# Graph attention gates and a mixture of experts: two stages run one after the other, or joined slot by slot

## The diff under test

The two stages become one block of 22 slots, all written out without a loop. In slot i the engines do the attention of slot i, the first expert layer of slot i, and the gates, the second layer and the combining of slot i - 2. The gates are computed for four blocks at a time from a small double tile of sums, with the ranking as one comparison of all pairs. PSUM is shared: the spread rows have three accumulators in place of four, and the hidden products and the experts have one each in place of four each. The copy of the gathered rows by ScalarE is gone (three gather tiles in place of two), as is the copy of indices by GpSimd; the spread maxima are summed over their three parts in PSUM. The core of the diff:

```diff
+        NG = 3
+        NX = 4
+        NHB = 3
+        NAS = 3
+        LAST_BLOCKS = -(-LAST_ROWS // P)
+        LAST = NB + 1
...
-        nd_all = sb("nd_all", [P, NBLK, ND])
-            gath = tsb("gath", [P, 2, UT, ROW])
-            held = tsb("held", [P, 2, UT, ROW])
+            gath = tsb("gath", [P, NG, UT, ROW])
-            as_ps = [two.enter_context(nc.psum_tensor(f"as_rows{k}", [P, TRI * P], F32)) for k in range(HEADS)]
-            am_ps = [two.enter_context(nc.psum_tensor(f"am_rows{k}", [P, UT // 2 * PARTS * 2 * HEADS], F32))
+            hidden = tsb("hidden", [P, NHB, NF, BATCH])
+            as_ps = [two.enter_context(nc.psum_tensor(f"as_rows{k}", [P, TRI * P], F32)) for k in range(NAS)]
+            am_ps = two.enter_context(nc.psum_tensor("am_rows", [P, UT, 2 * HEADS], F32))
+            hid_ps = two.enter_context(nc.psum_tensor("hid", [P, BATCH], F32))
+            out_ps = two.enter_context(nc.psum_tensor("experts", [P, EXP, D], F32))
-            hidden = tsb("hidden", [P, 2, NF, BATCH])
-            hid_ps = [three.enter_context(nc.psum_tensor(f"hid{k}", [P, BATCH], F32)) for k in range(NHID)]
-            out_ps = [three.enter_context(nc.psum_tensor(f"experts{k}", [P, EXP, D], F32)) for k in range(NOUT)]
...
+                    if i >= NG:
+                        pool.wait_ge(s_pay, i - NG + 1)
                     for t in range(UT):
+                        n = i * UT + t
                         nc.gpsimd.indirect_dma_start(
-                            gath[:, par, t, :], None, table,
-                            bass.IndirectOffsetOnAxis(ap=source_now[:, par, t:t + 1], axis=0),
-                            bounds_check=N - 1, oob_is_err=False).then_inc(s_gath[par], 16)
-
-                slots(pool, body)
+                            gath[:, i % NG, t, :], None, table,
+                            bass.IndirectOffsetOnAxis(ap=source[:, n:n + 1], axis=0),
+                            bounds_check=N - 1, oob_is_err=False).then_inc(s_gath[i % NG], 16)
...
+                        n = i * MX + tri * HEADS + h
+                        if n >= NAS:
+                            pe.wait_ge(s_mx, n - NAS + 1)
+                        nc.tensor.matmul(as_ps[n % NAS][:, :], part_sel[:, h, :], asT[:, tri * TRI * P:(tri + 1) * TRI * P],
                                          start=True, stop=True).then_inc(s_as, 1)
...
+                def layer1(i, f):
+
+                    n = i * NF + f
+                    if f == 0:
+                        pe.wait_ge(s_y2[i % 2], (i // 2 + 1) * 16)
+                    if n >= 1:
+                        pe.wait_ge(s_gelu, n)
+                    e, k = divmod(f, HALVES)
+                    nc.tensor.matmul(hid_ps[:, 0:cols_of(i)], w1_sb[:, e, k * P:(k + 1) * P], yTu[:, i % 2, 0:cols_of(i)],
+                                     start=True, stop=True).then_inc(s_hid, 1)
+
+                def layer2(i, b):
+
+                    n = i * UB + b
+                    if b == 0:
+                        pe.wait_ge(s_gelu, (i + 1) * NF)
+                    if n >= 1:
+                        pe.wait_ge(s_comb, n)
+                    nc.tensor.matmul(out_ps[:, :, :], onesb[:, :], b2_parts[:, :], start=True, stop=False,
+                                     skip_group_check=True)
+                    for e in range(EXP):
+                        for k in range(HALVES):
+                            mm = nc.tensor.matmul(out_ps[:, e, :], hidden[:, i % NHB, e * HALVES + k, b * P:(b + 1) * P],
+                                                  w2_sb[:, e, k, :], start=False, stop=(k == HALVES - 1),
+                                                  skip_group_check=True)
+                    mm.then_inc(s_ex, 1)
+
+                def body(i):
+                    j = i - 2
+                    blocks = blocks_of(j) if j >= 0 else 0
+                    if i < NB:
+                        layer1(i, 0)
+                    if blocks > 0:
+                        layer2(j, 0)
+                    if i < NB:
+                        turn_as(i, 0)
+                        turn_as(i, 1)
+                        spread_as(i, 0)
+                        spread_as(i, 1)
+                        layer1(i, 1)
+                        turn_as(i, 2)
+                        spread_as(i, 2)
+                        layer1(i, 2)
+                        spread_as(i, 3)
+                    if blocks > 1:
+                        layer2(j, 1)
+                    if i < NB:
+                        turn_hot(i, 0)
+                        spread_as(i, 4)
+                        layer1(i, 3)
+                        spread_as(i, 5)
+                        turn_hot(i, 1)
+                        layer1(i, 4)
+                    if i == NB:
+                        gather_sum(i - 1)
+                    if blocks > 2:
+                        layer2(j, 2)
+                    if i < NB:
+                        spread_as(i, 6)
+                        layer1(i, 5)
+                        spread_as(i, 7)
+                        turn_hot(i, 2)
+                        layer1(i, 6)
+                        if i >= 1:
+                            gather_sum(i - 1)
+                        layer1(i, 7)
+                    if blocks > 3:
+                        layer2(j, 3)
+                    if i < NB:
+                        spread_am(i)
+
+                pe.wait_ge(s_w1, 32)
+                for i in range(LAST + 1):
+                    if i == 2:
+                        pe.wait_ge(s_w2, 16)
+                        pe.wait_ge(s_b2m, 16 * PARTS)
+                    body(i)
...
+                def gelu(i, f):
+                    act.wait_ge(s_hid, i * NF + f + 1)
+                    if f == 0 and i >= NHB:
+                        act.wait_ge(s_ex, (i - NHB + 1) * UB)
+                    e, k = divmod(f, HALVES)
+                    nc.scalar.activation(hidden[:, i % NHB, f, 0:cols_of(i)], hid_ps[:, 0:cols_of(i)], ACT.Gelu,
+                                         bias=b1_sb[:, e, k:k + 1]).then_inc(s_gelu, 1)
+
+                def body(i):
+                    if i >= 2:
+                        deviation(i - 2)
+                    if i < NB:
+                        for k in range(NTP):
+                            mask(i, k)
+                    if 1 <= i <= NB:
+                        weights(i - 1)
+                    if i >= 2:
+                        gates(i - 2)
+                    if i < NB:
+                        gelu(i, 0)
+                        copy_turned(i, 0)
+                        copy_turned(i, 1)
+                        gelu(i, 1)
+                        copy_turned(i, 2)
+                        gelu(i, 2)
+                        copy_hot(i, 0)
+                        gelu(i, 3)
+                        copy_hot(i, 1)
+                        gelu(i, 4)
+                        gelu(i, 5)
+                        copy_hot(i, 2)
+                        gelu(i, 6)
+                        gelu(i, 7)
+
+                act.wait_ge(s_w1, 32)
+                for i in range(LAST + 1):
+                    body(i)
+                    if i == 0:
+                        act.wait_ge(s_b2, 1)
+                        for k in range(PARTS):
+                            act.dma_start(b2_parts[k:k + 1, :], b2_cut[0:1, k, :]).then_inc(s_b2m, 16)
...
+                def logits(i):
+
+                    dve.wait_ge(s_ame, i + 1)
+                    lg = logit[:, 0:UT, :]
+                    link(v.tensor_tensor(lg, gath[:, i % NG, :, HE:HE + HEADS], am_ps[:, :, 0:HEADS], ALU.add))
+                    leaky(lg)
+                    v.tensor_tensor(lg, lg, am_ps[:, :, HEADS:2 * HEADS], ALU.subtract).then_inc(s_log, 1)
...
+                def gate_variance(i):
+                    mine, a = nd[:, i % 2, :, :], agg16[:, :, :]
+                    link(v.tensor_scalar(inv[:, :, :], mine[:, :, HE:ND], 1e-16, None, ALU.add))
+                    link(v.reciprocal(inv[:, :, :], inv[:, :, :]))
+                    link(v.tensor_tensor(a.rearrange(h4, h=HEADS), mine[:, :, 0:HE].rearrange(h4, h=HEADS),
+                                         inv[:, :, :].unsqueeze(3).broadcast_to([P, UB, HEADS, EXP]), ALU.mult))
+                    link(v.tensor_tensor(a, a, row(bg), ALU.add))
+                    link(v.tensor_reduce(col[:, 0, :], a, AX_X, ALU.add))
+                    link(v.scalar_tensor_tensor(out=a, in0=wide(col[:, 0, :]), scalar=-1.0 / HE, in1=a,
+                                                op0=ALU.mult, op1=ALU.add))
+                    link(v.tensor_tensor(sq16[:, :, :], a, a, ALU.mult))
+                    link(v.tensor_reduce(col[:, 1, :], sq16[:, :, :], AX_X, ALU.add))
+                    v.tensor_scalar(col[:, 2, :], col[:, 1, :], 1.0 / HE, LN_EPS, ALU.mult, ALU.add).then_inc(s_sq, 1)
+
+                def gate_ranks(i):
+                    a = agg16[:, :, :]
+                    dve.wait_ge(s_sqd, i + 1)
```

(167 more changed lines are left out.)

526 lines of the change are left out of this document (136 added, 390 removed).

## What the kernel has to compute

```python
x = x + gnn(layernorm(x), item_feat, adj, ...)      # relu(adj @ h + b)
# then, on y = layernorm(x):
h = (y @ W_gat).reshape(M, HEADS, NUM_EXPERTS)      # 4 heads, 4 experts
a_src = (h * att_src).sum(-1); a_dst = (h * att_dst).sum(-1)
e = leaky_relu(a_src[src] + a_dst[dst], 0.2)
ee = exp(e - segment_max(e, dst)[dst])
alpha = ee / (segment_sum(ee, dst)[dst] + 1e-16)
agg = segment_sum(h[src] * alpha[:, :, None], dst).reshape(M, 16) + b_gat
scores = layernorm(agg, ln_gamma, ln_beta).reshape(M, HEADS, NUM_EXPERTS).mean(1)
topk_s, topk_i = top_k(scores, 2); w = softmax(topk_s)
for ei in range(NUM_EXPERTS):
    g = where(topk_i == ei, w, 0).sum(-1)
    out += g[..., None] * (gelu(y @ W1[ei] + b1[ei]) @ W2[ei] + b2[ei])
x = x + out
```

## The kernel as it stood

| | before |
|---|---|
| profiled execution | 3000.41 us |
| span of the profile | 2998.7 us, 36882 instructions |
| TensorE (PE) busy | 2455.1 us (82%) |
| VectorE (DVE) busy | 2324.1 us (78%) |
| GpSimd (POOL) busy | 1049.5 us (35%) |
| ScalarE (ACT) busy | 452.9 us (15%) |

### Profiler output for the unedited kernel

One profiled execution on the slowest core, in us unless ns is written; L12 is line 12 of the kernel. 1 busy time (PEld: TensorE's weight loads), 2 busy tenths in 40 slices (PEclk: granted clock), 3 DMA queues, 4 the chain that ended last, 5 costly groups with the idle time before them and its releaser, 6 DMA issues. The chain is left out here.

```text
span 2998.7 us, 36882 instructions
## 1 busy us (share of the span) xinstructions
PE 2455.1 (82%) x9539; PEld 1289.1 (43%) x9539; DVE 2324.1 (78%) x4204; ACT 452.9 (15%) x714; POOL 1049.5 (35%) x1027
## 2 busy tenths in 40 slices
PE   3698898998888888699999999925665666569998
PEld 3233333343333333366556566812232233236666
DVE  6799998898999999877677777737787787783333
ACT  3000000000000000000000000013232322233332
POOL 4100000000000000377777777467777777700000
PEclk9899999999999999899999999955555555569999
DMA  6999999999999999799899998531111111111111
GB/s 117 214 251 270 255 259 262 257 251 253 245 224 245 236 234 235 156 209 206 186 229 198 198 213 187 114 73 31 31 31 41 31 31 31 19 32 53 52 42 45
DMA packets 872034, 468.29 MB, mean 156 GB/s; under 512 B 83233, under 2 KB 863601, under 8 KB 871362
## 3 DMA queue, kind: packets, MB, share of 16 engines
q1 hardware_dynamic: 434146, 241.47, 36.7%
q10 hardware_dynamic: 406432, 216.32, 32.0%
q0 software_dynamic: 31296, 8.92, 3.2%
HBM read 449.33 MB, written 17.20 MB: 156 GB/s over the span
## 5 line engine op out<-in xcount | busy, mean ns | idle before, releaser
L736 PE MATMUL acc<-turned,h_items 128*128 128x512 f32 (+1 forms) x3120 | 1412.0, 600 | 137.0 <-DVE turned L958 135.5
L736 PEld LDWEIGHTS acc<-turned,h_items 128*128 128x128 f32 x3120 | 581.6, 194 | 858.5 <-issue 577.0
L958 DVE STREAM_TRANSPOSE turned<-raw 128x2048 f32<-128x2048 f32 (+3 forms) x360 | 876.2, 2434 | 53.3 <-DMA raw<-in_adj_dram 46.8
L651 POOL DMA_INDIRECT edge_lists<-pay,slot x480 | 500.1, 1042 | 1181.7 <-DVEq L318 1011.5
L1156 POOL DMA_INDIRECT gath<-node_table,source_now x480 | 495.4, 1032 | 157.6 <-issue 140.2
L1406 DVE CUSTOM_DVE_ANT_0 junk<-as_rows,maskT 128x384 bf16<-128x384 f32 x640 | 312.3, 554 | 22.3 <-PE as_rows L1196 21.4
L1196 PE MATMUL as_rows<-asT,part_sel 12*128 12x384 bf16 x640 | 259.8, 506 | 12.3 <-DVE mx L1406 12.3
L1174 PE MATMUL turned_ps<-identb,as_cut 128*12 128x128 bf16 x480 | 61.1, 308 | 237.8 <-DVE as_cut L1311 215.7
L924 DVE TENSOR_TENSOR hot_lane<-lane_bf,iota_lane 128x1024 bf16<-128x1024 bf16 x184 | 123.9, 673 | 169.0 <-PE hist_ps L698 168.8
L1670 DVE SCALAR_TENSOR_TENSOR x1u<-experts,gate_now,x1u 128x128 f32<-128x128 f32 x316 | 110.5, 350 | 183.3 <-PE experts L1561 174.9
L698 PE MATMUL hist_ps<-hot_blk,hot_lane 128*128 128x80 bf16 x1472 | 240.6, 328 | 0.0
(11 more groups left out here) (245 smaller groups left out, 1726.3 us busy)
## 6 DMA issues: line engine op xcount, KB each, us to landing
raw<-in_adj_dram SPq DMA_DIRECT2D x456, 256.0 KB
raw<-in_adj_dram ACTq DMA_DIRECT2D x456, 256.0 KB
raw<-in_adj_dram ACTq DMA_DIRECT2D x228, 320.0 KB
raw<-in_adj_dram SPq DMA_DIRECT2D x228, 320.0 KB
lane_bc<-edge_lanes SPq DMA_DIRECT2D x20, 768.0 KB, 4.2
edge_lists<-pay,slot POOLq DMA_INDIRECT x480
gath<-node_table,source_now POOLq DMA_INDIRECT x480
x_rows<-x ACTq DMA_DIRECT2D x20, 256.0 KB
```

Of the source, the lines that this page charges most:

```text
L651: nc.gpsimd.indirect_dma_start(lists, bass.IndirectOffsetOnAxis(ap=slot[:, j:j + 1], axis=0), pay[:, j:j + 1], None, bounds_check=NBLK * C ...
L736: mm = nc.tensor.matmul(acc[par][:, 0:cols], h_items[:, COFF[c] + b, :], t[:, 0:cols // 32, b, :], start=False, stop=False, skip_group_che ...
L958: v.transpose(turned[:, c % NT, 0:n].rearrange("p (g w) -> p g w", g=groups), span[:, 0:groups, piece * nb * 32:(piece + 1) * nb * 32]).th ...
```

## Timing with the edit

Run time went up by 0.87%.

The joined kernel took 3028.55 us (median of four runs, 3024.14 to 3037.28), the kernel before 3003.37 us: a ratio of 1.0087, 95% interval 1.0062 to 1.0112. It is slower by 25 us. The profiled execution of the joined kernel is the slowest of its four, 3037.28 us with a span of 3035.5 us, so the two traces differ by 36.8 us.

What follows compares the result with a forecast made beforehand. VectorE was to be the longest engine, 36 us per joined slot, about 47 us with 11 us of waits. 2999 - 340 + 257 + 45 gave about 2960 us; saved loop turns made it 2950 us, range 2840 to 3070 us.

Steps and rivals of the forecast that it cites:

- VectorE's work: Joined slot: 26 us of attention less about 1, plus combines 5.5 and gate operations 5, making VectorE longest at 36 us.
- the tail: Expert stage after attention: some 340 us with gate setup and bias products go; two draining slots add about 45 us.
- the term for waits: Joined slot: an estimated 11 us of waits on top of VectorE's 36 us, giving about 47 us per slot.
- expert products among the spread rows: TensorE, in order: second-layer block of about 2.5 us twice, first-layer products of 0.93 us, few accumulators to bridge them.
- the first two slots: Start of the joined stage: only 18 slots were lengthened, by 14.3 us each, 257 us in all.
- The rival named beforehand: Joined slots: clock stays at half, experts' 16 us per slot double, slots of 55 us, about 3100 us; slower 0.25.
- ScalarE's three table changes per slot: Joined slot: ScalarE swaps tables three times at 1.28 us, counted within the estimated 11 us of waits.

## Review

### Why the prediction was wrong

The prediction was 2950 us, in a range of 2840 to 3070 us; the time was 3028.55 us, slower than the 3003.37 us before. It gave a slower result one chance in four.

**The cause of the outcome.** Joining the stages saved 284 us behind the last attention slot and cost 316 us in the 19 slot lengths ahead of it, which grew from 33.8 to 50.4 us each. VectorE's added work is 156.7 of the 316 us, and the prediction had counted it. What it had priced too low is VectorE's wait for the rows that TensorE spreads over the lanes for the masked maxima: 241.4 us in these slots, against 21.4 us before, while the waits for gathered rows and loop turns fell by 95 us. TensorE's timeline shows it taking its products in the order of the program, and there the expert products of the first and second layer stand among the spread rows. With only those products cut down (five first-layer products of a slot to 32 of 512 columns, two of its four second-layer blocks to the bias) the kernel took 2882.07 us, 146 us less, and the waits fell to 67.2 us while VectorE's work stayed the same and the clock was lower still (0.62 against 0.71). That is the main cause, shown by taking it away.

**What was right: the tail.** The prediction took 340 us of expert stage away and put 45 us of draining back, 295 us net. The traces show 284 us, with the longer last attention slot in it.

**What was right: VectorE's work.** It put 36 us of VectorE work into a slot; measured were 35.0 us in the 17 slots that hold all the work. The combines (a block's gated experts added to its rows) cost 350 ns each as before, and GpSimd went from the limit to an engine that waits (284 us for VectorE's payload, between 2100 and 2900 us).

**The step that failed: the term for waits.** The prediction added 11 us of waits to a slot, as an estimate, for table changes of ScalarE and for expert products among the spread rows with few accumulators to bridge them, and got 47 us. The second of these was the right mechanism; its size was wrong. In the 17 slots that hold all the work a slot took 50.7 us: VectorE was idle for 15.7 us of it, 12.8 of them for spread rows. Against 47 us that is 3.7 us per slot, 63 us in all, more than the 49 us by which the prediction saw the kernel faster. Two faults lie in the term:

- The expert products were priced at the clock of the stage from which they came: 2.5 us for a second-layer block (a block's bias product and its eight expert products) and 0.93 us for a first-layer product, from the expert stage, where the clock is 1.00 from 2750 to 2850 us. In the joined slots the clock is at the lower of its two levels, 1.2 GHz, in most of the part where the rows are spread. TensorE pauses 3.9 us at the start of a slot for the cut rows, and the granted clock falls from 1.00 to 0.50 there; in the slot read it comes back 24 us later, in the one before 34 us later. In between a second-layer block takes 4.4 us with its bias and a first-layer product 2.1 us, and VectorE waits 4.0 us (a few transposes included) and 1.6 us for them. With the pauses filled by products without a use, which raised the mean clock of the slots from 0.71 to 0.87, the kernel took 2984.36 us, 44 us less than without. The Trainium skill, TensorE: Matmul & The Clock Gate, section "HAM oscillation — how this bites in real kernels", describes this pattern, a wait between bursts that lets the clock fall so that every burst starts slow; the trace agrees, with 0.77 in the pause and 0.50 in the 22 us behind it.
- Even at full clock, a block is not bridged. In the part of a slot with the clock at 1.00, VectorE still waits 2.72 us behind the second-layer block. TensorE starts that block 1.06 us late, when VectorE has combined the one before, as there is one accumulator for the experts; so it cannot run ahead while VectorE is busy, and the row behind it is wanted at once.

A smaller fault: the prediction let the first two slots keep their length, but the first-layer products are in them too, and they grew by 6.0 and 7.4 us. The clock from 1960 to 2040 us, which holds the first of them, was 0.50.

**The rival named beforehand.** It said that the clock stays at half and slots of 55 us give 3100 us. The side was right and the mechanism half right: the clock averages 0.71, as it recovers late in each slot, and the slot is 50.4 us.

**Rivals that fell.** ScalarE's three table changes per slot, which the prediction counted among the waits, are not the cause: with Gelu and the square root replaced by the exponential, so that no table changes, the kernel took 3042.94 us, 14 us more. The Trainium skill, ScalarE: Activation LUTs, section "What ACT_TABLE_LOAD costs", gives 1283 ns for the load and about 2.66 us for a whole switch; the trace agrees on 1283 ns, but the exponential starts 0.02 us after a load, so the larger figure does not show here. The lost fourth row accumulator is a minor part: with it put back the kernel took 3005.13 us, 23 us less, and the waits for rows were still 235.1 us.

**What stays open.** The shares of clock and order are not split to the end. The filled kernel's clock still dips in the middle of its slots, so 44 us is what that much clock gave back and not the clock's whole share; and filling moves work about on TensorE as well. That the expert products are the cause does not depend on the split. That it is their place among the rows, and not their amount, is argued and not shown by a run: no run moved them whole. The argument is that the filled kernel has TensorE busy for longer (822.9 against 756.7 us in the 19 slots) and is faster. No run gave the experts a second accumulator either, so its share of the wait of 2.72 us is not measured; the single accumulator of the hidden products held TensorE up for 0.8 us in the 19 slots.

### What to carry to other kernels

When work of an engine that runs in order is moved among rows that another engine wants one by one, price each inserted block where it will stand: its length at the clock of that place, less what the buffers between the two engines bridge. Here a pause of TensorE of 3.9 us ahead of such a stretch left more than half of it at half clock, so look in the trace for what TensorE does just before. Count slots from one event to the same event of the next slot in both traces: here the split into start, slots and tail named the wrong term at once.

### What the runs showed that I had not expected

- The granted clock can fall though the profile shows TensorE busy without a gap: in the kernel with filled pauses it was 0.60 in a stretch of 2.00 us with 2.00 us of busy time, after 6 us with 5.66 us busy at 1.00. That row gives no cause for it, and the ends of products are modelled in the profile; a busy share there is not a promise of the clock.
- The price of an accumulator is far from even: from three to two cost 87 us, from three to four gave back 23 us.
- Taking away three table changes of 1.28 us per slot made the kernel 14 us slower.
